# The second layer's attention made channel by channel, with VectorE's scan as running sum

## The chip, the cores and the metric

The kernel runs on one core of one Trainium2 chip. The metric is the device time of one execution in microseconds (us). The core's engines work side by side and synchronise by semaphores: TensorE (PE in the profile; PEld is its weight load), VectorE (DVE), ScalarE (ACT), GpSimd (POOL) and SyncE (SP), which only issues DMAs here. SBUF and PSUM have 128 partitions; PSUM is eight banks of 512 float32 words a partition. TensorE multiplies a stationary operand (its columns become output partitions) by a moving one (its columns become output columns), and writes PSUM alone.

## What is computed

Two layers, each attention and a mixture of experts, over 4 sequences of 512 tokens with 256 channels (2048 tokens). Each layer normalises x; attention and experts both read the normalised rows, and x grows by silu(experts) * attention, as the kernel is built. The change touches the second layer's attention, which is, per sequence:

```python
q = jnp.einsum('bsd,ed->bse', x, Wq) + bq
k = jnp.einsum('bsd,ed->bse', x, Wk) + bk
v = jnp.einsum('bsd,ed->bse', x, Wv) + bv
g = jax.nn.sigmoid(jnp.einsum('bsd,ed->bse', x, Wg) + bg)
kv_state = jnp.cumsum(k * v, axis=1)      # over the 512 tokens of a sequence
return q * kv_state * g
```

All other parts (the first layer's spectral attention and its experts; the second layer's router, its shared expert and its eight routed experts with gather and scatter) are computed as before.

## The kernel before

Every engine has its own program, an order written out by hand; a step starts when the semaphores it waits for have been raised. No planner and no priorities: on each engine the order in the code is the order of the work, and a waiting instruction holds all that stands behind it.

Products in float32 accuracy are made of float16 halves: `split_mm` (L653) issues three matmuls, high by high (L655), high by low (L656), low by high (L657). With 256 channels in two halves of 128 (`KC` = 2) one projection is six matmuls. Weights are scaled by `WS` = 64 before they are split.

Order of the stages: layer 0 (loads, normalising, spectra, running sum, experts), then the second layer's normalising and transposes (`transpose_xn`, L669), its router (`router(1, 4)`, 96 small matmuls, logits in bank 4), its attention, the shared expert on three sequences (`shared`, `EARLY` = 3), the routed experts, the shared expert on the last sequence, and the output.

The second layer's attention before:

- TensorE, `sequence1` (L847): per tile of 128 tokens `project1` makes two half projections of 512 columns, k and v in bank 0 or 1, q and g in bank 2 or 3. The tokens are stationary, the weights `wa1` move, the result has tokens as partitions. The bias is a first matmul of two rows into the same bank (L856: `ones2` by `ab2`, bias as high and low half), then twice `split_mm`. After the next tile's projection `cumulate` (L683) adds up k*v over tokens in float32: a triangular matrix by the tile (L693), plus ones by the tile before (L695) or by a prefix of tiles (L698), in banks 6 and 7.
- GpSimd, `prefix` (L517): adds whole tiles of k*v for `cumulate`. In front of layer 0 GpSimd also waits for the bias vector (L503), scales and splits it in three linked operations (L504 to L508), and only then converts layer 0's weights (L512 to L516); VectorE's first step of layer 0's spectra (L1281) waits for those.
- ScalarE, `gates` (L1115): copies k out of PSUM (L1121, shown under the helper's line L982) and takes the sigmoid of g (L1122).
- VectorE, `attention` (L1433): k*v (L1438), q*sigmoid (L1442), and the product with the running sum (L1448) into `s`.

Between sequence 0 and 1 TensorE counts tokens per expert (L872, L873), ScalarE takes an exponential and copies the counts, VectorE computes routing weights (`choices`, L1405). Before sequence 3 ScalarE makes the high halves (`split_high`, L1100) and VectorE the low halves (`low1`, `low2`) of the shared expert's weights. The shared expert's first matmul waits until VectorE's last product of the attention (L944), and its first layer (`first_layer`, L876) gives ScalarE nine units of 512 columns to put through gelu twice (L1146, L1147), VectorE to split (L1482), and, on the first sequence, four comparisons each (`slots`, L1517).

Of the kernel before, what the change touches and what calls it, by code (L numbers as in the profile page):

```python
# [36 lines left out]
ALU = mybir.AluOpType  # L37
# [4 lines left out]
P = 128  # L42
NSEQ, SEQ, D = 4, 512, 256
T = NSEQ * SEQ
NT = T // P
# [4 lines left out]
E = 8  # L50
# [51 lines left out]
def build(nc, a, out):  # L102
    ctx = ExitStack()
    with ctx:
# [54 lines left out]
        kcp = [work[:, q * 256:(q + 1) * 256] for q in range(2)]  # L159
        sig = [work[:, 512 + q * 256:768 + q * 256] for q in range(2)]  # L160
        qg = [work[:, 1024 + q * 256:1280 + q * 256] for q in range(TPS)]
# [15 lines left out]
        ab2 = sb("ab2", [2, 4 * D], F16)  # L177
        abf = sb("abf", [P, 4 * D // P], F32)
        abh = sb("abh", [P, 2, 4 * D // P], F16)
# [7 lines left out]
        ones2 = sb("ones2", [2, P], F16)  # L187
# [43 lines left out]
        def sem(name):  # L231
# [22 lines left out]
        s_bias_split = sem("bias_split")  # L254
        s_ab_set = sem("ab_set")
# [70 lines left out]
        s_cum_used = sem("cum_used")  # L326
# [21 lines left out]
            "cum_used": 2,  # L348
            "qg_made": 2,
            "xgT_set": 2,  # L350
# [23 lines left out]
        def _(sp):  # L374
# [8 lines left out]
            sp.sem_inc(s_cum_used, free["cum_used"])  # L383
            sp.sem_inc(s_qg_made, free["qg_made"])
            sp.sem_inc(s_xgT_set, free["xgT_set"])
# [97 lines left out]
        def _(pool):  # L483
# [3 lines left out]
            g.memset(ones2[:, :], 1.0).then_inc(s_ones_set, 1)  # L487
# [29 lines left out]
            def prefix(b, layer):  # L517

                made = (s_spectra, s_kvprod)[layer]
# [5 lines left out]
                pool.wait_ge(made, t + 2 + (free["spectra"], 0)[layer])  # L525
                apart(pool)

                pool.wait_ge(s_cum_ready, t + layer * NT + free["cum_ready"])
                apart(pool)
                g.tensor_tensor(pfx[0][:, :], tile(0), tile(1), ALU.add).then_inc(s_pfx_ready, 1)  # L530
                pool.wait_ge(made, t + 3 + (free["spectra"], 0)[layer])
                apart(pool)
                pool.wait_ge(s_pfx_ready, b * 2 + (layer * 2 * NSEQ + 1))
# [3 lines left out]
            with pool.Fori(0, NSEQ) as b:  # L537
                link.enter(b, TPS)
                prefix(b, 0)
# [45 lines left out]
            prefix(0, 1)  # L585

# [21 lines left out]
            for b in range(1, NSEQ):  # L608
                prefix(b, 1)
# [40 lines left out]
        def _(pe):  # L650
# [32 lines left out]
            def cumulate(b, j, layer):  # L683

                t = b * TPS + j
                pe.wait_ge((s_spectra, s_kvprod)[layer], t + 1 + (free["spectra"], 0)[layer])
                pe.wait_ge((s_z_made, s_cum_used)[layer], t - 1 + free["z_made"])
                dst = bank[(0, 6)[layer] + j % 2][:, 0:D]
# [5 lines left out]
                if j == 1:  # L694
                    ins = mm(dst, ones[:, :], tile(t - 1), start=False, stop=True)  # L695
                elif j > 1:
                    pe.wait_ge(s_pfx_ready, b * 2 + (layer * 2 * NSEQ + j - 1))
                    ins = mm(dst, ones[:, :], pfx[j - 2][:, :], start=False, stop=True)  # L698
# [3 lines left out]
            pe.wait_ge(s_ones_set, 2)  # L702
# [109 lines left out]
            for i in range(CHUNKS + LEAD + 1):  # L812
# [5 lines left out]
                if i < NT:  # L818
                    cumulate(i // TPS, i % TPS, 0)
# [24 lines left out]
            pe.wait_ge(s_ab_set, 32)  # L844
            pe.wait_ge(s_y0_set, 2 * NSEQ + free["y0_set"])

            def sequence1(b):  # L847

                def project1(j):

                    t = b * TPS + j
                    pe.wait_ge(s_qg_made, t - 1 + free["qg_made"])
                    for w in range(2):
                        dst = bank[2 * w + j % 2][:, :]
                        cs = slice(w * 2 * D, (w + 1) * 2 * D)
                        mm(dst, ones2[:, :], ab2[:, cs], start=True, stop=False)  # L856
                        for k in range(KC):
                            last = split_mm(dst, tok(t, k, xTh), tok(t, k, xTl), wa1[:, 0, k, cs], wa1[:, 1, k, cs],
                                            False, k == KC - 1)
                    last.then_inc(s_kvq_ready, 1)  # L860

                project1(0)
                for j in range(1, TPS):
                    project1(j)
                    cumulate(b, j - 1, 1)
                cumulate(b, TPS - 1, 1)

            sequence1(0)
# [3 lines left out]
            mm(bank[5][:, 0:2 * E * NT], tri[:, :], ohf, start=True, stop=True)  # L872
            mm(bank[5][:, 2 * E * NT:4 * E * NT], ones[:, :], ohf, start=True, stop=True).then_inc(s_counts_ready, 1)  # L873
            with pe.Fori(1, NSEQ) as b:
                sequence1(b)
            def first_layer(n0, rhs_h, rhs_l, cols, e, w1, between=None):  # L876

                for u in range(UNITS):
# [10 lines left out]
                    if between and u < ST:  # L889
                        between(u)  # L890
# [17 lines left out]
            def shared(b, n0, m0, w1, w2):  # L908
# [759 lines left out]
```

## Time and profile before

| what | value |
|---|---|
| time, median of 3 runs | 628.16 us (625.4 to 628.6) |
| the profiled execution's own time | 625.58 us |
| its span, first to last instruction | 623.6 us |
| mean granted clock of TensorE | 0.937 |
| busy: PE, PEld | 531.8 us (85%), 360.4 us (58%) |
| busy: DVE, ACT, POOL | 370.9 us (59%), 310.0 us (50%), 202.1 us (32%) |
| moved by DMA | 48.51 MB, mean 78 GB/s |
| second layer's attention, TensorE | 179.50 to 251.53 us |

Busy time is an average over stages with different limits; what an edit is worth is read from its own stage. Matmuls are pipelined: a recorded length is longer than the distance to the next start, so the cost of one is read from start to start. A timeline row is: start, length, engine, line, operation, output <- inputs, count, and in brackets the idle time before it and what ended it.

### The profile page before, as it was taken

The numbers are of one execution on the slowest core, as the hardware profiler recorded it, in microseconds if no ns is written. First come the engines' busy times: TensorE is split into PE (matmuls) and PEld (weight loads), VectorE is DVE, ScalarE is ACT, GpSimd is POOL, SyncE is SP. The second block draws the span as 40 slices with busy tenths as digits, with TensorE's granted clock in tenths as the row PEclk, the third lists the DMA queues.
The fourth block names the chain that finished last, engine by engine and source line by source line (L and its number), as shares of the span: only waits on it lengthen the run. The fifth ranks groups of instructions, "written<-read, shape, count | busy, mean of one in ns | idle before, by whom it ended". The sixth has DMA issues, their size and how long they took to land.

```text
span 623.6 us, 10693 instructions
## 1 busy us (share of the span) xinstructions
PE 531.8 (85%) x3703; PEld 360.4 (58%) x3708; DVE 370.9 (59%) x774; ACT 310.0 (50%) x602; POOL 202.1 (32%) x204
## 2 busy tenths in 40 slices
PE   1787579974289999997998999989898989999993
PEld 1542356643134444474665777768586868787762
DVE  5679969869964225724443737455555556555446
ACT  2444446565323122807354748373737474749390
POOL 3030153396532300005003070706153443140525
PEclk9999699976569999999899999989898999999997
DMA  8900000030220004012502070706162433351254
GB/s 257 301 5 0 0 2 1 0 136 1 67 68 1 1 0 135 1 35 86 169 1 76 13 199 12 202 17 184 35 168 50 144 75 118 60 151 27 28 150 135
DMA packets 38165, 48.51 MB, mean 78 GB/s; under 512 B 5782, under 2 KB 33686, under 8 KB 38098
## 3 DMA queue, kind: packets, MB, share of 16 engines
q1 hardware_dynamic: 29380, 37.26, 18.2%
q0 software_dynamic: 7920, 10.74, 9.3%
q8 instruction: 20, 0.33, 0.2%
q10 hardware_dynamic: 832, 0.08, 0.1%
q14 instruction: 13, 0.11, 0.0%
HBM read 37.06 MB, written 12.19 MB: 79 GB/s over the span
## 4 chain that ended last, share of the span: by engine, by line
PE 57%; DVE 21%; ACT 10%; issue 9%; DMA 1%; another core or an unknown queue 1%; ACTq 1%; DVEq 0%; SPq 0%
PE bank L655 15%; PE bank L657 15%; PE bank L656 14%; ACT hh L1147 3%; ACT big L982 2%; DVE early L1281 2%; ACT work L1146 2%; DVE big L1291 2%; PE bank L856 2%; DVE big L1210 2%; PE bank L693 2%; DVE stt L1189 1%; PE bank L752 1%; DVE xTl L1216 1%; DVE early L1517 1%
## 5 line engine op out<-in xcount | busy, mean ns | idle before, releaser
L1146 ACT ACTIVATE work<-bank,b 128x320 f32<-128x320 f32 (+1 forms) x160 | 92.2, 577 | 149.2 <-PE bank L657 139.1
L1482 DVE TENSOR_TENSOR hl<-work,hh 128x320 f16<-128x320 f32 (+1 forms) x160 | 85.3, 533 | 90.0 <-ACT hh L1147 69.3
L655 PE MATMUL bank<-big,hh 128*128 128x256 f16 x448 | 123.5, 276 | 2.8 <-DVE hl L1482 2.2
L656 PE MATMUL bank<-big,hh 128*128 128x256 f16 x448 | 123.3, 275 | 0.0
L657 PE MATMUL bank<-big,hl 128*128 128x256 f16 x448 | 123.2, 275 | 0.0
L626 POOL DMA_INDIRECT acc_rows<-ybuf,row x40 | 68.2, 1705 | 152.8 <-DVE ybuf L1561 147.3
L1147 ACT ACTIVATE hh<-bank,b 128x320 f16<-128x320 f32 (+1 forms) x160 | 92.2, 576 | 0.0
L655 PE MATMUL bank<-early,big 128*128 128x320 f16 x256 | 78.3, 306 | 10.1 <-ACT hh L1147 6.3
L657 PE MATMUL bank<-early,big 128*128 128x320 f16 x256 | 78.3, 306 | 0.0
L656 PE MATMUL bank<-early,big 128*128 128x320 f16 x256 | 78.2, 305 | 0.0
L615 POOL DMA_INDIRECT early<-xs_rows,idx x40 | 39.1, 978 | 86.8 <-DMA acc_rows<-big 41.9
L655 PEld LDWEIGHTS bank<-big,hh 128*128 128x128 f16 x448 | 44.2, 99 | 11.3 <-DVE ybuf L1561 2.9
L656 PEld LDWEIGHTS bank<-big,hh 128*128 128x128 f16 x448 | 44.2, 99 | 6.2
L657 PEld LDWEIGHTS bank<-big,hl 128*128 128x128 f16 x448 | 44.2, 99 | 5.7
L669 PE MATMUL bank<-ident,big 128*128 128x128 f32 x64 | 17.1, 405 | 29.9 <-DVE big L1210 23.6
L1561 DVE TENSOR_SCALAR ybuf<-bank,ws 128x256 f32<-128x256 f32 x40 | 19.2, 482 | 39.3 <-PE bank L904 25.5
L982 ACT ACTIVATE work<-bank 128x256 f32<-128x256 f32 (+1 forms) x33 | 12.7, 385 | 54.4 <-PE bank L657 53.4
L655 PEld LDWEIGHTS bank<-early,big 128*128 128x128 f16 x256 | 25.4, 99 | 23.0 <-ACT hh L1147 9.3
L669 PEld LDWEIGHTS bank<-ident,big 128*128 128x128 f32 x64 | 10.8, 202 | 36.1 <-issue 18.4
L657 PEld LDWEIGHTS bank<-early,big 128*128 128x128 f16 x256 | 25.5, 100 | 10.5
L656 PEld LDWEIGHTS bank<-early,big 128*128 128x128 f16 x256 | 25.5, 100 | 7.9
L1438 DVE SCALAR_TENSOR_TENSOR big<-bank,work 128x256 f32<-128x256 f32 (+1 forms) x16 | 6.8, 424 | 38.9 <-ACT work L982 38.9
(220 smaller groups left out, 1090.0 us busy)
## 6 DMA issues: line engine op xcount, KB each, us to landing
stA<-in_w SPq DMA_DIRECT2D x8, 1024.0 KB
stB<-in_w SPq DMA_DIRECT2D x8, 1024.0 KB
x<-in_x SPq DMA_DIRECT2D x4, 512.0 KB, 6.2
stB<-in_sw SPq DMA_DIRECT2D x2, 1024.0 KB
stA<-in_sw SPq DMA_DIRECT2D x2, 1024.0 KB
xs_rows<-early SPq DMA_DIRECT2D x4, 512.0 KB, 3.0
big<-acc_rows SPq DMA_DIRECT2D x4, 512.0 KB, 5.6
acc_rows<-big SPq DMA_DIRECT2D x3, 512.0 KB, 2.9
```

The costliest lines, as they stand in the source:

```text
L615: g.indirect_dma_start(xg[q][:, c, :], None, xs_dram[:, :], bass.IndirectOffsetOnAxis(ap=idx[:, c, e:e + 1], axis=0)).then_inc(s_gathered[ ...
L626: g.indirect_dma_start(acc_dram[:, :], bass.IndirectOffsetOnAxis(ap=row[:, c, e:e + 1], axis=0), ysb[q][:, c, :], None, compute_op=ALU.add ...
L655: mm(dst, lh, rh, start=start, stop=False)
L656: mm(dst, lh, rl, start=False, stop=False)
L657: return mm(dst, ll, rh, start=False, stop=stop)
L669: last = nc.tensor.transpose(bank[t % TPS][:, k * P:(k + 1) * P], xn[:, t, k * P:(k + 1) * P], ident[:, :])
L693: ins = mm(dst, tri[:, :], tile(t), start=True, stop=(j == 0))
L982: return fn(dst, src, ACT.Copy, **kw)
L1146: fn(hf[u % 3][:, 0:cols], src[:, 0:cols], ACT.Gelu, bias=bias, scale=1.0 / WS)
L1147: ins = fn(hh[:, u, col0:col0 + cols], src[:, 0:cols], ACT.Gelu, bias=bias, scale=1.0 / WS)
L1482: ins = v.tensor_tensor(hl[:, u, col0:col0 + cols], hf[u % 3][:, 0:cols], hh[:, u, col0:col0 + cols], ALU.subtract)
L1561: v.tensor_scalar(ysb[q][:, c, :], bank[5 + (q * ST + c) % 2][:, 0:D], ws[:, c, bass.ds(e, 1)], None, ALU.mult).then_inc(s_y_set, 1)
```

## The change

Each of 8 units (sequence b, channel half c) makes its four projections with the weights stationary and the sequence's 512 tokens moving, so the result has channels as partitions and tokens as columns, one bank each: k in bank c, v in bank 2 + c, g in bank 4, q in bank 5, for both halves alike. The biases are now one value a partition: ScalarE adds k's and g's in its copy and its sigmoid, VectorE adds v's and q's in the product. VectorE's `tensor_tensor_scan` makes the running sum along the row, in place. TensorE turns the 128 x 512 result back in four transposes into bank 6 + c, and ScalarE copies it to `s`. The last turn stands in the shared expert's first layer, after its third unit. Scratch rows move from `work` to `big[1]`; the counts' bank becomes 7; GpSimd's prefixes of this layer, the two-row bias tensors and their loads go.

```diff
+        kT, sigT, kvT, sT = ([big[1][:, (2 * m + q) * SEQ:(2 * m + q + 1) * SEQ] for q in range(2)]
+                             for m in range(4))
@@ SyncE
-            sp.dma_start(abf[:, :], a["b_attn"].rearrange("o (p j) -> (o p) j", p=P)).then_inc(s_bias_in, 16)
-            sp.wait_ge(s_bias_split, 1)
-            for q in range(2):
-                sp.dma_start(ab2[q:q + 1, :], abh[:, q, :]).then_inc(s_ab_set, 16)
+            sp.dma_start(ab[:, :], a["b_attn"].rearrange("o (c p) -> p (o c)", p=P),
+                         allow_slow_non_contiguous=True).then_inc(s_bias_in, 16)
@@ GpSimd
             pool.wait_ge(s_bias_in, 16)
-            g.tensor_scalar(abf[:, :], abf[:, :], WS, None, ALU.mult).then_inc(s_pool_link, 1)
-            pool.wait_ge(s_pool_link, link.next())
-            g.tensor_copy(abh[:, 0, :], abf[:, :]).then_inc(s_pool_link, 1)
-            pool.wait_ge(s_pool_link, link.next())
-            g.tensor_tensor(abh[:, 1, :], abf[:, :], abh[:, 0, :], ALU.subtract).then_inc(s_bias_split, 1)
+            g.tensor_scalar(ab[:, 0:KC], ab[:, 0:KC], 1.0 / (WS * WS), None, ALU.mult)
+            g.tensor_scalar(ab[:, KC:3 * KC], ab[:, KC:3 * KC], WS, None, ALU.mult).then_inc(s_bias_set, 1)
...
-            prefix(0, 1)
...
-            for b in range(1, NSEQ):
-                prefix(b, 1)
@@ TensorE
-            pe.wait_ge(s_ab_set, 32)
...
+            def project1(b, c):
+                n = b * KC + c
+                for w, slot, used in ((0, c, s_k_copied), (1, 2 + c, s_kvprod), (3, 4, s_sig_ready), (2, 5, s_qg_made)):
+                    pe.wait_ge(used, n + (1 if w < 2 else 2))
+                    cs = slice(w * D + c * P, w * D + (c + 1) * P)
+                    for k in range(KC):
+                        last = split_mm(bank[slot][:, :], wa1[:, 0, k, cs], wa1[:, 1, k, cs],
+                                        xTh[:, k, bass.ts(b, SEQ)], xTl[:, k, bass.ts(b, SEQ)], k == 0, k == KC - 1)
                     last.then_inc(s_kvq_ready, 1)
+            def turn_s(b, c):
+                n = b * KC + c
+                pe.wait_ge(s_sT_made, n + 1)
+                pe.wait_ge(s_s_copied, n - 1 + free["s_copied"])
+                if c == 1:
+                    pe.wait_ge(s_pos_copied, 1)
+                for j in range(TPS):
+                    last = nc.tensor.transpose(bank[6 + c][:, j * P:(j + 1) * P], sT[c][:, j * P:(j + 1) * P], ident[:, :])
+                last.then_inc(s_s_turned, 1)
+            pe.wait_ge(s_lg_set, 2)
+            project1(0, 0)
+            project1(0, 1)
...
+            turn_s(0, 0)
             with pe.Fori(1, NSEQ) as b:
-                sequence1(b)
+                project1(b, 0)
+                turn_s(b - 1, 1)
+                project1(b, 1)
+                turn_s(b, 0)
...
-            pe.wait_ge(s_cum_used, NT + free["cum_used"])
-            shared(0, 0, 0, w1p[1], w2p[1])
+            pe.wait_ge(s_k_copied, NSEQ * KC + free["k_copied"])
+            pe.wait_ge(s_kvprod, NSEQ * KC + free["kvprod"])
+            pe.wait_ge(s_sig_ready, NSEQ * KC + free["sig_ready"])
+            pe.wait_ge(s_qg_made, NSEQ * KC + free["qg_made"])
+            shared(0, 0, 0, w1p[1], w2p[1], lambda u: turn_s(NSEQ - 1, 1) if u == 2 else None)
@@ ScalarE
             def gates(b):
+                for c in range(KC):
+                    n = b * KC + c
+                    act.wait_ge(s_kvq_ready, n * 4 + 1)
+                    act.wait_ge(s_kvprod, n - 1 + free["kvprod"])
+                    fn(kT[c], bank[c][:, :], ACT.Identity, bias=ab[:, c:c + 1],
+                       scale=1.0 / (WS * WS * WS)).then_inc(s_k_copied, 1)
+                    act.wait_ge(s_kvq_ready, n * 4 + 3)
+                    act.wait_ge(s_qg_made, n - 1 + free["qg_made"])
+                    fn(sigT[c], bank[4][:, :], ACT.Sigmoid, bias=ab[:, 3 * KC + c:3 * KC + c + 1],
+                       scale=1.0 / WS).then_inc(s_sig_ready, 1)
+                    if c == 1:
+                        attended(b, 0)
+                    elif not isinstance(b, int) or b > 0:
+                        attended(b - 1, 1)
+            def attended(b, c):
+                act.wait_ge(s_s_turned, b * KC + (c + 1) + free["s_turned"])
+                copy(s[:, bass.ts(b, TPS), c * P:(c + 1) * P],
+                     bank[6 + c][:, :].rearrange("p (j d) -> p j d", j=TPS)).then_inc(s_s_copied, 1)
@@ VectorE
             def attention(b):
+                for c in range(KC):
+                    n = b * KC + c
+                    dve.wait_ge(s_kvq_ready, n * 4 + 2)
+                    dve.wait_ge(s_k_copied, n + 1 + free["k_copied"])
+                    v.scalar_tensor_tensor(kvT[c], bank[2 + c][:, :], ab[:, KC + c:KC + c + 1], kT[c],
+                                           ALU.add, ALU.mult).then_inc(s_kvprod, 1)
+                    dve.wait_ge(s_kvprod, n + 1 + free["kvprod"])
+                    v.tensor_tensor_scan(kvT[c], ones[:, 0:1].to_broadcast([P, SEQ]), kvT[c], 0.0,
+                                         ALU.mult, ALU.add).then_inc(s_dve_link, 1)
+                    dve.wait_ge(s_kvq_ready, n * 4 + 4)
+                    dve.wait_ge(s_sig_ready, n + 1 + free["sig_ready"])
+                    dve.wait_ge(s_s_turned, n - 1 + free["s_turned"])
+                    v.scalar_tensor_tensor(sT[c], bank[5][:, :], ab[:, 2 * KC + c:2 * KC + c + 1], sigT[c],
+                                           ALU.add, ALU.mult).then_inc(s_qg_made, 1)
+                    dve.wait_ge(s_dve_link, link.next())
+                    dve.wait_ge(s_qg_made, n + 1 + free["qg_made"])
+                    v.tensor_tensor(sT[c], sT[c], kvT[c], ALU.mult).then_inc(s_sT_made, 1)
```

## Rows read from the trace of the kernel before

**Rows 1.** The page's chain of waits, shares of the span by engine

```profile
PE 57%; DVE 21%; ACT 10%; issue 9%; DMA 1%; another core or an unknown queue 1%; ACTq 1%; DVEq 0%; SPq 0%
```

**Rows 2.** Windows: start:end, length, busy us (instructions) of each engine, clock, DMA share, GB/s

```profile
179.50:182.70 3.20, 3.20 (x10) 0.81 (x8) 2.79 (x10) 0.00 (x0) 0.00 (x0) 0.50 0.49 164
...
179.50:251.53 72.03, 70.56 (x287) 30.37 (x285) 28.82 (x75) 17.84 (x39) 12.22 (x30) 0.98 0.11 37
```

**Rows 3.** TensorE's timeline in one sequence: start, length, engine, line, operation

```profile
216.26 0.39 PE L856 MATMUL bank<-ab,ones 2*128 2x512 f16 x1
...
223.03 0.59 PE L693 MATMUL bank<-big,tri 128*128 x2
...
223.56 0.39 PE L856 MATMUL bank<-ab,ones 2*128 2x512 f16 x1
...
226.91 0.59 PE L693 MATMUL bank<-big,tri 128*128 x2
...
227.87 0.38 PE L856 MATMUL bank<-ab,ones 2*128 2x512 f16 x1
...
231.21 0.59 PE L693 MATMUL bank<-big,tri 128*128 x2
...
233.56 0.39 PE L856 MATMUL bank<-ab,ones 2*128 2x512 f16 x1
```

**Rows 4.** TensorE's timeline at the start of the shared expert

```profile
251.53 0.38 PE L655 MATMUL bank<-xTh,big 128*128 128x512 f16 x1 [0.71 <-DVE s L1448]
...
252.82 0.38 PE L655 MATMUL bank<-xTh,big 128*128 128x512 f16 x1
```

**Rows 5.** TensorE's timeline in layer 0: two float32 transposes, then a projection

```profile
86.84 0.38 PE L743 MATMUL bank<-ident,work 128*128 128x128 f32 x2
...
87.06 1.03 PE L752 MATMUL bank<-work 128*128 128x256 f32 x4
```

**Rows 6.** VectorE's timeline in the shared expert, first and second unit

```profile
254.57 0.69 DVE L1482 TENSOR_TENSOR hl<-work,hh 128x512 f16<-128x512 f32 x1 [2.51 <-ACT hh L1147]
...
256.03 0.69 DVE L1482 TENSOR_TENSOR hl<-work,hh 128x512 f16<-128x512 f32 x1
```

**Rows 7.** VectorE's timeline at the end of the second router

```profile
179.60 0.29 DVE L1225 COPY lg<-bank 128x128 f32<-128x128 f32 x1 [2.82 <-PE bank L657]
```

**Rows 8.** VectorE: two groups by line, then two rows of its timeline

```profile
L1482 DVE TENSOR_TENSOR hl<-work,hh 128x512 f16<-128x512 f32 x32 | 22.1, 692 | 25.2 <-ACT hh L1147 21.9 <-issue 3.3
...
L1281 DVE TENSOR_REDUCE early<-work 128x32 f32<-128x512 f32 x16 | 16.1, 1005 | 1.9 <-POOL hl L516 1.7 <-ACT work L1019 0.2
...
234.30 2.28 DVE L1454 SCALAR_TENSOR_TENSOR big<-stA,big 128x2048 f16<-128x2048 f32 x1
...
236.50 2.28 DVE L1461 SCALAR_TENSOR_TENSOR big<-stB,big 128x2048 f16<-128x2048 f32 x1
```

**Rows 9.** ScalarE: one row of its timeline, one group by line (150 to 330)

```profile
231.95 1.91 ACT L982 ACTIVATE big<-stA 128x2048 f16<-128x2048 f32 x1
...
L1146 ACT ACTIVATE work<-bank,b 128x512 f32<-128x512 f32 x24 | 16.5, 687 | 30.4 <-PE bank L657 27.1 <-remote 2.7
```

**Rows 10.** GpSimd's and VectorE's timelines in front; DMA queues (2 to 4 us, then whole)

```profile
32.30 0.23 POOL L504 TENSOR_SCALAR abf<-abf 128x8 f32<-128x8 f32 x1 [24.74 <-DMA abf<-in_b_attn]
...
33.03 0.29 POOL L512 CAST ident<-ident 128x128 f16<-128x128 f32 x1
...
36.73 1.01 DVE L1281 TENSOR_REDUCE early<-work 128x32 f32<-128x512 f32 x1 [1.73 <-POOL hl L516]
...
q10 hardware_dynamic: 469, 0.04, 15.9%
...
q1 hardware_dynamic: 29380, 37.26, 18.2%
```

**Rows 11.** TensorE's timeline before the stage: transposes, then the router's first matmul

```profile
173.90 2.00 PE L669 MATMUL bank<-ident,big 128*128 128x128 f32 x6 [1.70 <-DVE big L1210]
...
176.84 0.19 PE L655 MATMUL bank<-rwh,xTh 128*128 128x8 f16 x1 [0.93 <-DVE xTl L1216]
```

More of the change, by code:

```diff
@@ L516, in _, with prefix @@
             g.tensor_copy(ffn0, natural).then_inc(s_prep, 1)
-            def prefix(b, layer):
-                made = (s_spectra, s_kvprod)[layer]
+            def prefix(b):
                 t = b * TPS
@@ L538, in _ @@
                 link.enter(b, TPS)
-                prefix(b, 0)
+                prefix(b)
                 for j in range(TPS):
@@ L681, in router, with cumulate @@
                 last.then_inc(s_logits_ready, 1)
-            def cumulate(b, j, layer):
+            def cumulate(b, j):
                 t = b * TPS + j
-                pe.wait_ge((s_spectra, s_kvprod)[layer], t + 1 + (free["spectra"], 0)[layer])
-                pe.wait_ge((s_z_made, s_cum_used)[layer], t - 1 + free["z_made"])
-                dst = bank[(0, 6)[layer] + j % 2][:, 0:D]
+                pe.wait_ge(s_spectra, t + 1 + free["spectra"])
+                pe.wait_ge(s_z_made, t - 1 + free["z_made"])
+                dst = bank[j % 2][:, 0:D]
                 def tile(k):
@@ L870, in _ @@
+            project1(0, 1)
             ohf = oh[:, :, :, :].rearrange("p t k e -> p (t k e)")
             pe.wait_ge(s_prob_sub, 1)
-            mm(bank[5][:, 0:2 * E * NT], tri[:, :], ohf, start=True, stop=True)
-            mm(bank[5][:, 2 * E * NT:4 * E * NT], ones[:, :], ohf, start=True, stop=True).then_inc(s_counts_ready, 1)
+            mm(bank[7][:, 0:2 * E * NT], tri[:, :], ohf, start=True, stop=True)
+            mm(bank[7][:, 2 * E * NT:4 * E * NT], ones[:, :], ohf, start=True, stop=True).then_inc(s_counts_ready, 1)
@@ L888, in first_layer @@
                     last.then_inc(s_unit_ready, 1)
-                    if between and u < ST:
+                    if between:
                         between(u)
@@ L906, in second_layer, with shared @@
                     ins.then_inc(s_y_ready, 1)
-            def shared(b, n0, m0, w1, w2):
+            def shared(b, n0, m0, w1, w2, between=None):
                 first_layer(n0, lambda k: xTh[:, k, bass.ts(b, SEQ)], lambda k: xTl[:, k, bass.ts(b, SEQ)], SEQ, E,
-                            w1)
+                            w1, between)
                 second_layer(m0, TPS, w2, E, lambda c: n0, lambda c: c % 2)
@@ L928, in expert @@
                     ns = slice(h * CAP, (h + 1) * CAP)
-                    turn = (lambda c: turn_gathered(e + 1, 1 - q, c)) if following and h == 1 else None
+                    turn = (lambda u: turn_gathered(e + 1, 1 - q, u) if u < ST else None) if following and h == 1 else None
                     first_layer(n0 + h * UNITS, lambda k: xgT[q][:, 0, k, ns], lambda k: xgT[q][:, 1, k, ns], CAP,
@@ L1115, in gates @@
             def gates(b):
-                for j in range(TPS):
-                    t = b * TPS + j
-                    act.wait_ge(s_kvq_ready, t + 1)
-                    act.wait_ge(s_qg_made, t - 1 + free["qg_made"])
-                    copy(kcp[j % 2], bank[j % 2][:, 0:D]).then_inc(s_k_copied, 1)
-                    fn(sig[j % 2], bank[2 + j % 2][:, D:2 * D], ACT.Sigmoid, scale=1.0 / WS).then_inc(s_sig_ready, 1)
+                for c in range(KC):
[16 more added lines that the diff above has]
+                     bank[6 + c][:, :].rearrange("p (j d) -> p j d", j=TPS)).then_inc(s_s_copied, 1)
+            act.wait_ge(s_bias_set, 1)
             tables("sigmoid_and_others")
@@ L1128, in _ @@
             act.wait_ge(s_counts_ready, 1)
-            copy(ybuf[:, 0:4 * E * NT], bank[5][:, :]).then_inc(s_pos_copied, 1)
+            copy(ybuf[:, 0:4 * E * NT], bank[7][:, :]).then_inc(s_pos_copied, 1)
             tables("sigmoid_and_others")
@@ L1135, in _, with gelu_units @@
             gates(NSEQ - 1)
[L1136 to L1138 removed]
+            def gelu_units(n0, col0, cols, e, between=None):
                 for u in range(UNITS):
@@ L1151, in gelu_units @@
                     ins.then_inc(s_hi_ready, 1)
+                    if between:
+                        between(u)
             tables("gelu_and_others")
```

82 lines of the change are left out of this document (25 added, 57 removed).

## The prediction

> **What bounds the kernel now.** I read the chain of waits first: 57% of it is TensorE, 21% VectorE [rows 1], so a change is worth what it takes off the engine that ends last in its own stage. Then the stretch of the changed stage, 179.50 to 251.53 us: TensorE is busy 70.56 of 72.03 us, VectorE 28.82, ScalarE 17.84, GpSimd 12.22 [rows 2]. TensorE bounds this stage. Its first 3.20 us run at a granted clock of 0.50, the 1.2 GHz level; the stage's mean is 0.98, so what follows is at 2.4 GHz.
>
> What fills TensorE stands in its timeline for one sequence, 216.26 to 233.56 = 17.30 us [rows 3]. The running sum takes 0.53 us for tile 0 (223.03 to 223.56), 0.96 for tile 1 (226.91 to 227.87) and 2.35 for tiles 2 and 3 (231.21 to 233.56, with a wait in it): 3.84. The other 13.46 are eight half projections of seven matmuls (one bias, six products), 1.68 each. Tile 0 has one float32 matmul and tile 1 two, so one takes 0.43 us, and the step from float32 back to float16 costs 0.10.
>
> **The change, part by part.** The product matmuls are as many as before: 16 tiles x 2 halves x 6 = 192, and 8 units (a sequence and a channel half) x 4 projections x 6 = 192, all of 512 columns. That weights stand still is worth nothing by itself. What goes is the bias matmul in each half projection and the running sum. I therefore build TensorE's new stage up from rows and set it against 72.03.
>
> 1. Projections. The shared expert already has weights stationary and 512 tokens moving; its seventh matmul starts 252.82 - 251.53 = 1.29 us after its first [rows 4], so six take 1.295. Against 1.68 the bias cost 0.39 x 32 = 12.4 us. It now rides in ScalarE's and VectorE's evictions. New: 32 x 1.295 = 41.4 us.
> 2. Running sum. All of it goes, 3.84 x 4 = 15.4, with GpSimd's prefix adds of this layer (off the path). New: 0.
> 3. Turning back. A unit adds four transposes of 128x128 float32. A pair takes 86.84 to 87.06 = 0.22 us at full clock [rows 5], so four 0.44, and 0.10 for the change of type: 0.54. Seven stand in the stage: 3.8. The eighth is put into the shared expert behind its third unit. There VectorE paces, one split and four comparisons every 256.03 - 254.57 = 1.46 us [rows 6] against TensorE's 1.295; its first split comes 3.04 us after the stage's end, so the fourth at 3.04 + 3 x 1.46 = 7.4. With the transposes TensorE ends the fourth unit at 4 x 1.295 + 0.54 = 5.7 and ScalarE, with one more copy, at about 7.2. Price 0; without that cover 0.54 plus a copy of 0.69.
> 4. Start and counts. The sigmoid's projection uses the bank of the router's logits, so TensorE waits for VectorE's copy of them, 179.60 + 0.29 [rows 7]; it starts at 179.96 instead of 179.50: 0.46. From there to 182.70 the low clock costs half of 2.74: 1.4. The two count matmuls are float32: 0.9.
> 5. VectorE. A unit costs it two reads of a PSUM bank, a scan and a product. A 512-column operation with a float32 input takes 0.69 us [rows 8]. The scan is not in this trace: from below a plain 512-column operation, 0.69; from above two such passes, a product and an add, 1.38. I take 1.0, the 512-column reduction's 1005 ns [rows 8], the nearest row, since it too carries a value along the row. Back to back operations overlap by 0.08 us (234.30 + 2.28 against 236.50) [rows 8]; dependent ones I give a gap of 0.03. A unit takes 0.72 + 0.92 + 0.72 + 0.61 = 2.97 us of VectorE beside 4 x 1.295 + 0.54 = 5.72 of TensorE: hidden, except in the last sequence.
> 6. The last sequence. ScalarE first copies out a turned unit, then makes the high halves of the shared expert's weights, 1.91 us each [rows 9]; VectorE makes the low halves, 2.20 apart [rows 8], before its attention of sequence 3. From the end t (about 216) of the transposes of sequence 2's first channel half in TensorE's order: copy to t + 0.9, high half to t + 2.8, low halves to t + 7.2, a whole unit 2.97, and 2.33 to the second unit's gate product: t + 12.5. TensorE's own work is 2 x 5.72 = 11.4. The shared expert now waits for that gate product, and the whole shared expert stands behind the wait: 1.05. With a scan of 0.69 it is 0.4, with 1.38 it is 1.8.
> 7. ScalarE has three operations of 512 columns a unit, 0.69 each [rows 9], 2.1 us of 5.72. Its copy of a turned unit waits for TensorE, and the next unit's copy of k is queued behind it, but that bank fills 1.3 us after the transposes: 0. A late copy would cost at most 0.69 a unit.
> 8. The bias load. It was 128 packets of 32 B; now it is 1024 of 4 B, 64 for each of 16 DMA engines instead of 8. It matters: GpSimd waits for it until 32.30, and the first step of layer 0's spectra waits 1.73 us for the weight conversion that stands behind it on GpSimd [rows 10]. ScalarE's small loads give 5.1 us of engine time (15.9% of 16 engines in 2 us) for 469 packets, 11 ns each; all packets of SyncE's queue average 18.2% of 16 x 623.6 us / 29380 = 62 ns [rows 10]. So it lands 56 x 11 ns = 0.6 us later, or at worst 64 x 62 ns less the old 0.5, 3.5. Against it three linked operations (32.30 to 33.03) become two independent ones, -0.35. I take the row of the small packets: +0.3. From below, no later landing: -0.35; from above +3.1. Its issue hides in the backlog ahead of it in the queue. What SyncE no longer does (a wait and two loads) stood before a much longer wait: 0.
>
> On the scan the Trainium skill speaks against the change: its page "DVE: opcode table, instruction layouts, handler registers and perf-mode slots" (section Datapath and trigger behaviour) says that the built-in scan feeds its result back over stages and runs at half throughput. By that an estimate is twice the row of 0.69, 1.38 us, and 1.8 instead of 1.05 in part 6; no row before shows it.
>
> **Sum.** Stage: 0.46 + 41.4 + 1.4 + 0.9 + 3.8 + 1.05 = 49.0 us against 72.03, ending near 228.5: -23.1. In front +0.3: -22.8. Behind it I found no transfer that starts at a time of its own; expert weights load after the shared expert's low halves, which start near 219 instead of 234.30 [rows 8]. The profiled execution took 625.58 us, so 602.8. The three runs' median, 628.16, is 2.6 above it; whether that is scatter or an offset three runs don't say, so I put the median at 604.5.
>
> **Rivals.**
> - The clock. It rose about 5.8 us after TensorE resumed at 176.84 [rows 2, 11]. The new gap of 0.46 us could put the rise off by the router's 2.6 us and the gap: 3.1 us more at half speed, +1.5: 606. For: the gap is new. Against: gaps up to 1.70 us were there just before [rows 11], and no row shows that a short one counts.
> - The bias load becomes a wait: 62 ns a packet, +3.1 instead of +0.3: 607. For: the chain behind it on GpSimd is already waited for. Against: small packets took 11 ns.
> - The wait moves into the middle. Banks 4 and 5 are single, so a late sigmoid or gate product stops TensorE. If each of four units lost one projection's 1.295 us: +5.2, 609.5. Against: by part 5 gate products come about 2.5 us ahead of need.
> - The change does less than it says: if weight loads, not the columns, set the pitch of these six matmuls, they would keep the 1.68 us of a group, and 12.4 us stay: 617. Against: the shared expert's pitch, with as many weight loads.
> - The gain is given back later, half of it: 616. For: later stages have loads and gathers. Against: they are released by steps that shift too.
> - Slower: each 4-byte packet waits for its own round trip, in front of layer 0, where GpSimd, then VectorE, then all else stand behind it. It decides from 22.8 / 64 = 0.36 us a packet: then the load lands 23 us late. At 1 us a packet it would be 64 us late, 666. Against: that is 30 times the row of small packets.
>
> **How the numbers follow.** Forecast 0.57 (its own range 600 to 607), clock 0.17, bias load 0.08, a wait in the middle 0.07, less than said or given back 0.07, slower 0.02, and 0.02 for less than 600. A measurement can tell about 0.5% (3 us) from no change. The range takes in the bounds of the scan (-0.6, +0.8), of the bias (-0.7, +2.8), the clock (+1.5), the scatter between profile and median (2.6) and a wait in the middle: 600 to 611. Faster by over 0.5%: 0.96; within: 0.02; slower: 0.02.
>
> **What would show it.** Right: no two-row matmuls and no float32 sums in the stage; groups of six 1.29 apart; four transposes in 0.44 to 0.55 us between them, with no wait before them; one wait of about 1 us before the shared expert, ended by VectorE's gate product; a stage of 48 to 50 us; a scan of 0.7 to 1.4 us; GpSimd's bias operation at 32.7 to 33.5 us. Wrong: waits of TensorE inside the sequences; a scan of over 3.7 us (then VectorE's unit is longer than TensorE's); the first spectra step later than 38 us; a clock that rises after 184 us.

## The result and the profile after

The changed kernel takes 610.84 us (median of 10 runs, 607.80 to 614.40), the kernel before in the same comparison 629.36 (625.40 to 632.53): ratio 0.9704, 95% interval 0.9671 to 0.9736, 18.5 us faster. The forecast was 604.5, which is 6.3 less; the measured median lies at the upper end of the range of 600 to 611. The profiled execution took 612.14 us (span 610.3) where the sum said 602.8.

The chain of waits, in shares of the span by engine, is to be held against [rows 1]: TensorE falls from 57 to 50%.

```profile
PE 50%; DVE 22%; issue 12%; ACT 12%; another core or an unknown queue 2%; DMA 1%; ACTq 1%; DVEq 0%; SPq 0%
```

The windows of the stage (columns as in [rows 2]). From its start to the first matmul of the shared expert it lasts 50.86 us, against 72.03. The granted clock is 0.50 in the projections' first 5.08 us (first window) and rises at 188.3, so 5.4 us of projections run at the low level, against 3.20 before.

```profile
182.92:188.00 5.08, 5.08 (x13) 1.78 (x14) 3.21 (x12) 0.69 (x1) 0.00 (x0) 0.50 0.29 97
188.00:233.08 45.08, 43.25 (x213) 21.60 (x212) 34.03 (x45) 22.12 (x29) 8.91 (x22) 1.00 0.14 47
182.22:233.08 50.86, 48.39 (x227) 23.42 (x225) 37.80 (x58) 22.81 (x30) 8.91 (x22) 0.94 0.16 52
```

TensorE's timeline, against [rows 3, 4]: the last router matmul and the start; one projection of six and the next (214.06, 215.35); one turn (219.24 to 219.68); the end of the stage, with both waits for VectorE's gate product.

```profile
182.12 0.17 PE L651 MATMUL bank<-rwh,xTl 128*128 128x8 f16 x1
182.92 0.59 PE L649 MATMUL bank<-xTh,wa 128*128 128x512 f16 x1 [0.63 <-DVE lg L1244]
...
214.06 0.38 PE L649 MATMUL bank<-xTh,wa 128*128 x1
...
215.35 0.38 PE L649 MATMUL bank<-xTh,wa 128*128 x1
...
219.24 0.60 PE L859 MATMUL bank<-ident,big 128*128 128x128 f32 x4
219.68 0.38 PE L649 MATMUL bank<-xTh,wa 128*128 x1
...
229.53 0.39 PE L649 MATMUL bank<-xTh,wa 128*128 x1 [0.19 <-DVE big L1465]
...
230.84 0.60 PE L859 MATMUL bank<-ident,big 128*128 128x128 f32 x4
233.08 0.38 PE L649 MATMUL bank<-xTh,big 128*128 128x512 f16 x1 [1.65 <-DVE big L1465]
```

So the span's 13.3 us of difference are three parts: the front +2.7 (the second layer's router starts at 179.56, before at 176.84 [rows 11]), the stage -21.2 (72.03 to 50.86), what follows +5.2. The front's part is not the bias load. GpSimd's bias operation stands where it stood (32.37, against 32.30 [rows 10]); it is TensorE's clock that fell at 34.7 us, so that VectorE now waits for the layer-0 projections. GpSimd's and VectorE's timelines, then two windows:

```profile
32.37 0.22 POOL L506 TENSOR_SCALAR ab<-ab 128x2 f32<-128x2 f32 x1 [24.82 <-DMA ab<-in_b_attn]
...
37.14 1.01 DVE L1300 TENSOR_REDUCE early<-work 128x32 f32<-128x512 f32 x1 [2.56 <-ACT work L1023]
```

```profile
34.00:36.00 2.00, 2.00 (x17) 0.91 (x14) 0.29 (x1) 0.00 (x0) 2.00 (x2) 0.67 0.00 0
36.00:38.00 2.00, 2.00 (x6) 0.70 (x5) 0.86 (x1) 0.60 (x1) 0.50 (x1) 0.50 0.00 0
```

What follows the stage is the same to 0.1 us up to the first split shown here (100.60 us after the stage's end, against 100.53); then the expert loop is longer. Windows, one expert each (from one split of the expert weights by ScalarE to the next), first two of before, then three of after; the last expert in this list is the first one without a gather.

```profile
352.06:384.30 32.24, 30.47 (x255) 23.45 (x253) 17.95 (x33) 19.00 (x39) 13.46 (x10) 1.00 0.41 107
384.30:418.41 34.11, 31.48 (x256) 24.55 (x254) 17.99 (x33) 19.13 (x40) 13.19 (x10) 0.95 0.39 101
```

```profile
333.68:367.92 34.24, 31.64 (x255) 24.76 (x253) 17.97 (x33) 19.01 (x40) 13.19 (x10) 0.95 0.39 101
...
470.92:505.24 34.32, 31.64 (x255) 24.74 (x253) 17.99 (x33) 19.13 (x39) 13.22 (x10) 0.95 0.38 99
505.24:535.07 29.83, 29.77 (x255) 23.91 (x253) 17.96 (x33) 18.86 (x40) 8.36 (x5) 1.00 0.37 93
```

In each of the experts 1 to 5 ScalarE stands still for about 2.7 us, and TensorE after it for 2.4, with a clock of 0.50 for 3.4 us soon behind that. Here are the timelines of ScalarE, TensorE and GpSimd in one of them; the profile names no releaser of ScalarE's wait ("remote"):

```profile
387.99 0.52 ACT L1164 ACTIVATE hh<-bank,b 128x320 f16<-128x320 f32 x1
391.22 0.53 ACT L1163 ACTIVATE work<-bank,b 128x320 f32<-128x320 f32 x1 [2.71 <-remote]
...
389.39 0.39 PE L920 MATMUL bank<-ident,early 128*128 128x128 f16 x4
392.22 0.31 PE L649 MATMUL bank<-early,big 128*128 128x320 f16 x1 [2.44 <-ACT hh L1164]
...
383.77 1.02 POOL L609 DMA_INDIRECT early<-xs_rows,idx  x1 [0.30 <-issue]
...
388.89 0.96 POOL L609 DMA_INDIRECT early<-xs_rows,idx  x1 [0.30 <-issue]
```

The trace's semaphore records say what ScalarE waited for: TensorE's signals that units were done. Normally one arrives 0.31 us after the unit's last matmul starts; here (start of that matmul, arrival, us; a few of the records are missing elsewhere, none here):

```
385.60 385.91    386.41 387.35    387.23 391.01    388.04 391.08    389.26 391.16
```

The third was due at 387.54 and came 3.5 us late, then three in 0.15 us, 2.1 us after the fifth gather of the series began. The kernel before shows the same at its gathers (a signal at 407.28, 2.0 us after the fifth at 405.27). But in experts 1 and 5 of its profile one signal came through early in between: ScalarE lost 1.26 and then 0.46 us, TensorE 0.99 and 0.70, and the clock stayed at 1.00.

### The profile page after: what moved, and what is told of

It reads as the page before. It is cut to its first block, busy times and chain, and to the rows that moved or that the text cites. A ratio compares the mean times of both kernels' runs of the same rounds, so it can differ in the third digit from the quotient of the medians.

```text
span 610.3 us, 10473 instructions
## 1 busy us (share of the span) xinstructions
PE 513.4 (84%) x3647; PEld 357.7 (59%) x3652; DVE 380.6 (62%) x758; ACT 314.6 (52%) x594; POOL 198.3 (32%) x194
## 3 DMA queue, kind: packets, MB, share of 16 engines
q1 hardware_dynamic: 29988, 37.25, 18.5%
## 4 chain that ended last, share of the span: by engine, by line
PE 50%; DVE 22%; issue 12%; ACT 12%; another core or an unknown queue 2%; DMA 1%; ACTq 1%; DVEq 0%; SPq 0%
PE bank L651 13%; PE bank L649 13%; PE bank L650 13%; ACT hh L1164 5%; ACT big L986 3%; DVE early L1300 2%; ACT work L1163 2%; DVE big L1310 2%; DVE stt L1208 2%; DVE big L1229 2%; DVE hl L1503 1%; PE bank L746 1%; DVE xTl L1235 1%; DVE early L1538 1%
## 5 line engine op out<-in xcount | busy, mean ns | idle before, releaser
L649 PE MATMUL bank<-early,big 128*128 128x320 f16 x256 | 79.6, 311 | 14.2 <-ACT hh L1164 13.2
L651 PE MATMUL bank<-early,big 128*128 128x320 f16 x256 | 79.5, 310 | 0.0
L650 PE MATMUL bank<-early,big 128*128 128x320 f16 x256 | 79.4, 310 | 0.0
L649 PEld LDWEIGHTS bank<-early,big 128*128 128x128 f16 x256 | 25.9, 101 | 25.7 <-ACT hh L1164 15.6
L651 PEld LDWEIGHTS bank<-early,big 128*128 128x128 f16 x256 | 25.9, 101 | 11.1
L650 PEld LDWEIGHTS bank<-early,big 128*128 128x128 f16 x256 | 25.9, 101 | 8.5
L1474 DVE SCALAR_TENSOR_TENSOR big<-stA,big 128x2048 f16<-128x2048 f32 x10 | 22.9, 2293 | 9.9 <-ACT big L986 9.9
L542 POOL TENSOR_TENSOR work<-work 128x112 f32<-128x112 f32 x16 | 10.8, 677 | 56.0 <-DVE work L1324 56.0
```

The costliest lines, as they stand in the source:

```text
L649: mm(dst, lh, rh, start=start, stop=False)
L650: mm(dst, lh, rl, start=False, stop=False)
L651: return mm(dst, ll, rh, start=False, stop=stop)
L1474: v.scalar_tensor_tensor(w1p[q][:, 1, :, :].rearrange("p k f -> p (k f)"), stA[:, :], WS, w1p[q][:, 0, :, :].rearrange("p k f -> p (k f)") ...
```

## The experiments

This table collects what their profiles say, in us: how long TensorE's clock stood at 0.50 near 34 to 41 us in front; the time from the second router's first matmul to the rise of the clock; the stage, here from that same first matmul to ScalarE's first high half in the shared expert; and the five experts 1 to 5 together.

```
                        front   to rise   stage    experts 1-5
before                   0       5.9      76.93    166.4
after                    3.4     8.7      55.75    171.6
after_again              3.4     8.8      55.79    171.5
before_no_bias           0       5.8      64.22    169.7
before_with_gap          3.4     8.7      78.59    165.9
before_no_gather         6.8     8.9      78.35    149.5
before_spread_gathers    6.8     5.8      76.94    149.5
after_no_gather          0       9.0      55.89    149.1
after_spread_gathers     0       9.1      55.92    149.1
after_spread_gathers_2   3.4     8.8      55.75    149.1
after_gathers_ahead      3.4     8.8      55.78    149.5
after_logits_bank7       3.4     5.5      53.77    170.0
after_early_low_halves   6.8     9.1      54.56    167.4
after_all_three          6.8     5.5      52.37    149.1
```

**The bias matmul's price.** The two-row matmul of each half projection is dropped from the kernel before:

```diff
-mm(dst, ones2[:, :], ab2[:, cs], start=True, stop=False)
 ... split_mm(dst, ..., False, k == KC - 1)   ->   k == 0, k == KC - 1
```

> The kernel before without its bias matmuls in the second layer's projections (their bias is left out of the sum). Prediction's step 1: a half projection falls from 1.68 to 1.295 us, 32 x 0.39 = 12.4 us off the stage. Rival: the bias matmul costs only a pitch of 0.216 us like any matmul of 512 columns, 6.9 us in all, and the other 5.5 came from the weights standing still while tokens move, which the prediction held to be worth nothing.

Measured: 613.90 us, ratio 0.9769 (0.9691 to 0.9846), and the stage 12.7 us shorter (76.93 to 64.22). The tokens are stationary here, and six matmuls take 1.29, as with stationary weights after the change. TensorE's timeline shows the start of a half projection behind a running sum, the start of the next one, and the sum behind it.

```profile
215.87 0.38 PE L655 MATMUL bank<-wa,xTh 128*128 128x512 f16 x1
...
217.16 0.38 PE L655 MATMUL bank<-wa,xTh 128*128 128x512 f16 x1
...
218.46 0.59 PE L693 MATMUL bank<-big,tri 128*128 x2
```

The rival is out: a bias matmul cost 0.39 to 0.40 us (12.7 / 32), near twice the pitch of 0.216, and stationary weights are worth nothing by themselves.

**Leaving the gathers out.** `gather` returns at once for experts 2 to 7, and TensorE's wait is for the first series alone. Those experts' rows are then not fetched; TensorE turns the rows of experts 0 and 1 again.

```diff
+if e > 1:
+    return
-pe.wait_ge(s_gathered[q], (e - q) * (8 * ST) + 16 * ST)
+pe.wait_ge(s_gathered[q], 16 * ST)
```

> The changed kernel without the gathers of experts 2 to 7 (their tokens' rows are left out; TensorE turns the rows of experts 0 and 1 again). Theory: in every expert with a gather, TensorE's signals to ScalarE come up to 3.4 us late around the fifth of the five gather transfers (the signal that ScalarE waits for at 388.5 us was due at 387.54 and came at 391.01), TensorE then stands still for 2.4 us and runs on at half clock. Without the gathers experts 1 to 5 fall from 34.3 us each to the 29.8 us of expert 6, which has none: 5 x 4.5 = 22 us, near 589 us; if only the stall goes, to 32.2 each, near 600 us. Rival: the stall is ScalarE's own (its code, its registers) and has nothing to do with gathers: still 34.3 each, 611 us.

> The kernel before, without the gathers of experts 2 to 7 (left out as in the run of the changed kernel). Theory: the late signals are in this kernel too (at 375.11, 407.28, 441.38 us), only that what is waited for differs: experts 1 to 5 fall from 32.2 to 34.1 each to 29.8, 18 us off the profiled 625.6: near 608 us; and the distance to the changed kernel without gathers is then 20 to 21 us, front and stage alone (-21.2 + 2.7 in the profiles, the front possibly by chance), with the 5 us of the expert loop gone. Rival: the 5 us in the expert loop belong to the change: this kernel loses less than the changed one does, and the distance is 23 us or more, the forecast's -22.8.

Measured: 587.92 us (583.71 to 589.81; ratio 0.9372, 0.9306 to 0.9438) and 607.04 (606.66 to 611.64; 0.9667, 0.9601 to 0.9733). Windows of experts 1 and 2, changed kernel first:

```profile
327.67:357.50 29.83, 29.77 (x256) 23.86 (x253) 17.96 (x33) 18.86 (x40) 9.74 (x5) 1.00 0.40 94
357.50:387.32 29.82, 29.75 (x255) 23.87 (x253) 17.95 (x33) 18.85 (x39) 8.36 (x5) 1.00 0.38 93
```

```profile
355.08:385.17 30.09, 30.03 (x255) 23.43 (x253) 17.96 (x33) 18.84 (x40) 9.72 (x5) 1.00 0.40 93
385.17:414.98 29.81, 29.75 (x255) 23.83 (x253) 17.96 (x33) 18.83 (x40) 8.34 (x5) 1.00 0.37 93
```

The stalls go with the gathers, in both kernels; ScalarE's own code is out as the cause. By the profiles the changed kernel lost 22.4 us to them in experts 1 to 5, the kernel before 16.9. That is not all: the series that is issued during expert 0 makes TensorE wait 1.21 and about 0.4 us there too, in both kernels (the waits end at 322.56 and 323.97 in the changed one, at 340.97 and 342.34 in the one before). The distance of the times, 19.1, comes with intervals of some 4 us on either time, so it doesn't decide between the 20 to 21 and the 23 that were expected.

**Spreading the gathers.** Each gather waits for progress of the expert that runs:

```diff
 for c in range(ST):
+    if e > 1:
+        pool.wait_ge(s_hf_split, (e - 2) * (2 * UNITS) + U0 + 3 * c + 2 + free["hf_split"])
     g.indirect_dma_start(xg[q][:, c, :], ...)
```

> The changed kernel; each of the five gathers of an expert (2 to 7) waits for three more units of the expert that runs (VectorE's splits 2, 5, 8, 11, 14 of its 18), so that they stand 2.4 us or more apart instead of 1.25 back to back. Theory: TensorE's signals are held up by transfers that come back to back, for the first three gathers of a series leave them on time and the last two hold them (due at 388.57, come at 391.08): spread, each expert falls from 34.3 us toward the 29.8 of one without gathers, to 30 to 32, so 12 to 20 us off: 592 to 600. Rival: each gather holds the signals by itself: the stalls are spread too, 34 us an expert, 610 us.

(This expectation has a signal due at 388.57; by the records above, 388.04 + 0.31, it was due at 388.35.)

> The kernel before with its gathers spread in the same way. Theory: the hold of TensorE's signals is in both kernels and has nothing to do with the change: here, too, experts 1 to 5 fall to 29.8 us each, and the time to about 605 us, as without gathers (607.0). The distance to the changed kernel with spread gathers is then the stage alone, about 21 us. Rival: the change made the stalls: this kernel gains less than 15 us.

> The changed kernel with spread gathers again, in the same runs as the kernel before with spread gathers. Theory: 584 to 586 us; less the other's time it gives the change without the hold: -21 us (the stage's -21.2 in the profiles), 1.8 us short of the forecast -22.8: clock 1.2, end wait 0.8. Rival: part of the shortfall lies elsewhere: the distance is -19 us or less.

Measured: 584.62 us (ratio 0.9327, 0.9246 to 0.9409) in the first comparison; in the second 609.25 (606.70 to 611.81; 0.9717, 0.9676 to 0.9759) for the kernel before and 584.73 (583.45 to 588.31; 0.9344, 0.9301 to 0.9387) for the changed one. All rows are fetched, ScalarE and TensorE have no such wait in any of these experts, and each takes what it takes without gathers; the gain is larger than the 12 to 20 us I had expected of the changed kernel. Windows, changed kernel first:

```profile
327.80:357.61 29.81, 29.75 (x255) 23.84 (x254) 17.95 (x33) 18.83 (x39) 13.17 (x10) 1.00 0.46 117
```

```profile
355.25:385.34 30.09, 30.03 (x255) 23.42 (x253) 17.94 (x33) 18.83 (x39) 13.20 (x10) 1.00 0.45 114
```

The three rivals are out. The distance between the kernels grows from 18.5 to 24.5 us, more than the 21 I expected: their stages differ by 21.2 as before, and in the profiles 2.8 more come from the front, where the kernel before had 6.8 us at the low clock and the changed one 3.4. Whether that held for the other timed runs no run says; the lowest runs are 23.3 apart.

**Moving the gathers.** The series for expert e+3 is put ahead of the scatter of e:

```diff
+gather(2, 0)
 for e in range(E):
-    if e + 2 < E:
-        gather(e + 2, e % 2)
+    if e + 3 < E:
+        gather(e + 3, (e + 1) % 2)
     scatter(e, e % 2)
```

> The changed kernel with each gather series one place earlier on GpSimd: the rows of expert e+3 are fetched as soon as those of e+1 are turned, in the second half of expert e, not after the scatter of e-1 in the first half. Theory: the hold goes with the series: the signals of units of the first half are on time and the late ones are in the second half or the second layer; there TensorE has turns of the next expert behind it, so the price is 0 to 2.4 us an expert: 599 to 611. Rival: the stall is bound to its place in the first half, whatever the gathers do: 34.3 us an expert with the same wait before the same unit.

Measured: 591.84 us (ratio 0.9436, 0.9358 to 0.9514), better than the 599 to 611 of my theory; experts 1 to 5 take 29.8 us, but for one of 30.3. The hold went with the series: TensorE's signal of the first output tile, due at 365.34, came at 367.00, 2.0 us after the fifth gather began at 364.97. It cost nothing because VectorE, which waits for it, was making the low half of the next weights:

```profile
365.35 2.29 DVE L1475 SCALAR_TENSOR_TENSOR big<-stA,big 128x2048 f16<-128x2048 f32 x1 [0.97 <-issue]
367.56 0.48 DVE L1583 TENSOR_SCALAR ybuf<-bank,ws 128x256 f32<-128x256 f32 x1
```

So the hold belongs to a back-to-back series, and its price to who waits at that moment. The edit also puts two series behind one another into expert 0, where TensorE waits 1.94 us.

**The gap and the clock.** Logits in bank 7 take the gap away (`router(1, 7)`, `logits(1, 7)`, without the wait for the copy); one line puts it into the kernel before:

```diff
+pe.wait_ge(s_lg_set, 2)
 sequence1(0)
```

> The changed kernel with the router's logits in PSUM bank 7, so that the projections don't wait for VectorE's copy. Theory: the gap of 0.63 us in front of the projections put off the rise of TensorE's clock; without it the rise comes about 5.8 us after the router's start, as in the kernel before, at 185.4 instead of 188.0: 2.6 us at full instead of half speed, 1.3, and 0.3 to 0.5 for the gap: -1.7 us. Rival: the gap has no say on the clock: the rise stays 5.1 us behind the first projection, and -0.5 us is all.

> The kernel before; TensorE waits for VectorE's copy of the logits ahead of the projections, as the changed kernel does. Theory: the gap of about 0.6 us puts off the rise of the clock: it comes 8.7 us after the router's start instead of 5.9, so the stage is 0.5 + 1.4 = 1.9 us longer. Rival: the gap has no say; the rise stays 5.9 us after the router's start and the stage is 0.3 to 0.5 us longer.

Measured: 606.82 us (ratio 0.9657, 0.9585 to 0.9730; the changed kernel has 0.9704) and 627.17 (1.0012, 0.9974 to 1.0051): both differences are too small for the times. The stages show them: 2.0 us shorter without the gap, 1.7 longer with it, near the 1.7 and 1.9 that the theory had. Windows, bank 7 first, then the kernel before with its gap:

```profile
184.00:186.00 2.00, 2.00 (x7) 0.72 (x6) 1.79 (x7) 0.41 (x1) 0.00 (x0) 0.56 0.52 177
186.00:188.00 2.00, 2.00 (x11) 0.94 (x10) 1.86 (x6) 0.28 (x1) 0.00 (x0) 1.00 0.00 0
```

```profile
186.00:188.00 2.00, 2.00 (x5) 0.58 (x5) 0.30 (x2) 0.00 (x0) 0.00 (x0) 0.50 0.00 0
188.00:190.00 2.00, 2.00 (x9) 0.72 (x8) 0.76 (x2) 0.66 (x2) 0.00 (x0) 0.96 0.00 0
```

In the table all eight profiles with the gap have the late rise (8.7 to 9.1 us), five of the six without it the early one (5.5 to 5.9); the sixth (before_no_gather) shows that something else can delay it too.

**The end wait.**

```diff
 gates(1)                  attention(1)
+split_high(0, 1)         +low1(0, 1)
 gates(2)                  attention(2)
-split_high(0, 1)         -low1(0, 1)
                          +low2(0, 1)   # moved from here
 gates(NSEQ - 1)           attention(NSEQ - 1)
```

> The changed kernel; ScalarE's high halves of the shared expert's weights stand one sequence earlier, VectorE's low halves one each ahead of sequences 2 and 3. Prediction's part 6: the low halves make VectorE late in the last sequence, TensorE waits 0.19 and 1.65 us for it. Theory: VectorE is on time again, the last gate product comes 0.3 us after its projection: about 0.2 us are left of 1.84, -1.6 us. Rival: the same 4.4 us of low halves (2.3 each) make VectorE late in the middle instead (unit 3.6 + 2.3 against TensorE's 5.6), TensorE waits there 0.5 to 1 us and the gain is under 1 us.

Measured: 608.19 us (ratio 0.9678, 0.9607 to 0.9749), 4.1 under the changed kernel in the same runs, which is not the edit's own gain: the profile has the stage 1.2 us shorter, and experts 1 to 5 cost 167.4 instead of 171.5 though their code is the same. Of the two waits one of 0.61 is left, none appeared in the middle, and the low halves cost TensorE nothing there:

```profile
234.71 0.38 PE L649 MATMUL bank<-xTh,big 128*128 128x512 f16 x1 [0.61 <-DVE big L1465]
```

What remains is the wait for the last gate product itself, which I had put at 0.2.

**The changed kernel again.**

> The changed kernel once more, unchanged. Theory: the slow stretch of TensorE's clock in the front (34.7 to 38.1 us, 2.7 us of the profiles' difference) is chance, for it is missing in the changed kernel without gathers and there in the kernel before without gathers: it may be there or not, and no bias load stands at it. The stalls in the expert loop are not chance: 34.3 us in each of experts 1 to 5; the late rise of the clock in the stage (188.0) again, if it follows from the gap. Rival: the front's 2.7 us belong to the change: there again.

Measured: 612.29 us (609.47 to 612.56; ratio 0.9733, 0.9654 to 0.9812). The experts 1 to 5 and the late rise repeat to 0.1 us. So did the slow stretch in front, and with that alone the rival would stand; but one and the same program, the changed kernel with spread gathers, has it in one of its two profiles and not in the other, and the kernel before, with the front unchanged, has it in three of its five. So it comes and goes by chance, and is worth about 2.5 us for each 3.4 us of it; whether the change makes it more frequent (seven of nine profiles have it) so few profiles don't tell. Windows of the first profile with spread gathers, then of the second:

```profile
36.00:38.00 2.00, 2.00 (x11) 0.91 (x10) 0.95 (x1) 0.96 (x2) 0.17 (x1) 1.00 0.00 0
```

```profile
36.00:38.00 2.00, 2.00 (x6) 0.70 (x5) 1.01 (x1) 0.60 (x1) 0.29 (x1) 0.50 0.00 0
```

**All three edits.**

> The changed kernel with the three edits that gained: spread gathers, logits in bank 7, low halves one sequence earlier. Theory: they act in different places and add: 585 - 2.0 - 1.3 = 581 to 582 us. Rival: what one gives the other takes (the wait for VectorE comes back as the start moves ahead): 584 us.

Measured: 584.87 us (580.82 to 585.08), ratio 0.9322 (0.9283 to 0.9361): 41.9 us under the kernel before. In the profile the edits add: from the router's first matmul (181.73) TensorE has no wait but the 0.60 at the end of the stage, which takes 52.37 against 55.75. The times are not the 581 to 582 of the theory: they come out near the rival's 584, and the 3.4 us don't show beside 584.73 for spread gathers alone. This profile's router began 2.3 us later, for a longer slow stretch in front, but whether that held for the timed runs no run says. That the three edits beat spreading alone is not shown.

## Why the prediction was right in kind, and 6 us short

- Steps 1 and 2, the bias matmuls and the running sum: right. Groups of six are 1.29 apart and the bias alone is worth 12.7 where I had 12.4; no float32 sum is left in the stage but the counts (0.86).
- Step 3: turns cost 0.44, not 0.54; seven save 0.7. The eighth stands in the shared expert, as said.
- Step 4, mis-sized: the wait was 0.63, not 0.46, and the clock at half speed cost 2.7 us (half of 5.4), not 1.4. This was the clock rival, given 0.17; it said +1.5 and is worth 1.7 to 2.0 with the gap. I had argued against it that no row shows that a short gap counts; none showed the contrary either. My own sign of being wrong, a clock that rises after 184 us, came: it rose at 188.3.
- Steps 5 and 6, mis-sized: the waits at the end are 1.84 together, not 1.05, and my estimate was 0.8 short: two scans of 1.23 instead of 1.0 account for about 0.45, TensorE's shorter turns for 0.2, the rest lies in VectorE's reads of PSUM (0.75 where I had 0.69) and in the gaps between dependent operations (0.04 and 0.10 where I had 0.03, for which no row stood). VectorE's groups by line:

```profile
L1460 DVE TENSOR_TENSOR_SCAN big<-ones,big 128x512 f32<-128x512 f32 x8 | 10.1, 1268 | 0.3
L1457 DVE SCALAR_TENSOR_TENSOR big<-bank,ab,big 128x512 f32<-128x512 f32 x8 | 6.0, 746 | 5.7 <-PE bank L651 5.7
```

  The scans' mean is 1.27 us (most take 1.23). I took 1.0, and had put 1.8 us of wait to a scan of 1.38. The Trainium skill ("DVE: opcode table, instruction layouts, handler registers and perf-mode slots", section Datapath and trigger behaviour) has the scan at half throughput; the trace agrees nearly, 1.23 to 1.27 against 1.38, twice the 0.69 of a plain operation.
- Step 7, no wait in the middle: right; the wait of 0.19 stands in the last sequence and belongs to step 6, though by the letter a wait inside a sequence was one of my signs of being wrong. Step 8: the bias load's 1024 packets of 4 B cost nothing (32.37 against 32.30), below my +0.3.
- The stage came to 50.86 where I had 49.0: 1.9 of the shortfall (72.03 less 49.0 is 23.0, not the sum's 23.1).
- "Behind it I found no transfer that starts at a time of its own": this step failed. The gathers shift with all else, but the hold of TensorE's signals around them has a price that is no constant: in experts 1 to 5 it took 5.2 us more of the changed kernel than of the profile before. This is the rival of a gain given back, at a quarter of the gain instead of half. The stage doesn't force it: with spread gathers the distance is 24.5 us, with the forecast's 22.8 within what the times can tell, and edits that leave the gathers alone move the five experts nearly as much (166.4, 169.7 and 165.9 in the kernel before and its variants, 171.6, 171.5, 170.0 and 167.4 in the changed one).
- The sum of it: the profile after is 9.3 us above 602.8, made up (by the spans, and to 0.2) of 1.9 in the stage, 5.2 behind it and 2.4 in front, where chance had left the profile before without a slow stretch. In the medians 6.3 are left, since I had added 1.7 and the profile after lies 1.3 above its own. The profile I built on was 3.8 us under the median of ten runs.
- That 610.84 lies inside the range is in part luck: the range had no term for the expert loop, and its upper end was the room for a wait in the middle, which didn't come.

Open: why in the kernel before a signal sometimes gets through in the middle of the hold and in the changed kernel less often. In its expert 1, which is a cheap one in all three profiles (32.2 to 32.3 us), the third gather begins 0.25 us later than in the changed kernel; elsewhere, its cheap expert 5 included, gathers and TensorE's units up to the hold stand at the same times to each other in both, to 0.1 us.

## What to carry to other kernels

Before the stage that changes is priced, ask which periodic stall in the rest of the kernel is paid by luck: unequal lengths of equal iterations (32.24 and 34.11 us in one loop) are its sign. Here the stalls cost one kernel 17 us (626.73 to 609.25 with spread gathers) and the other as much as 28 (612.29 to 584.62), about as much as the change brought, or more. A biased projection pays for its bias matmul like for two others; an eviction that is made anyway, on an engine off the critical path, takes the bias along at no cost to TensorE. A gap of 0.6 us in front of a long stretch of TensorE cost three times its length here (1.7 to 2.0 us), by the clock behind it.

## What the runs showed of the hardware that I had not expected

In the changed kernel's experts five indirect gathers issued 1.25 to 1.35 us apart hold TensorE's completion signals for up to 3.5 us, until 2.0 to 2.1 us after the fifth began; issued 1.9 to 3.3 us apart they cost no wait. Three signals then come within 0.15 us, though the work between two takes 0.82, which speaks for late signals, not late matmuls; the trace models the matmuls' ends and can't prove it. The Trainium skill ("SBUF — State Buffer", section SBUF: two separate sides) says that engine and DMA ports are disjoint and that TensorE never waits on anyone there. Whether a port or the way of the signals is at work no run here tells; that gathers back to back cost TensorE 2.4 us an expert there, and the low clock behind that, is measured.
